# A two-layer LSTM over gathered rows: POOL's gathers at most three steps ahead of PE in the first eight gathered steps of each layer, five after them

## The edit

POOL gets a second bound on how far it may run ahead. In turns 3 to 7 of each layer it waits until PE has ended the step that was gathered three turns earlier; from turn 8 on it waits for the step five turns earlier, as before. Turns 0 to 2 of a layer keep the earlier rule. The ring still has five steps, and nothing waits for landings that didn't before.

```diff
@@ -60,6 +60,7 @@
     HN = N // 2
     XS = len(BY_ONEHOT)
     DEEP = 5
+    LEAD, FILLING = 3, 8
     SLOTS = DEEP * K
     fetched = [(l, t) for l in range(2) for t in range(1, T) if t not in DIRECT]
     TILES = E // P
@@ -432,11 +433,15 @@
 
             pool.memset(eps_col[:, :], EPS).then_inc(eps_ready, 1)
             pool.wait_ge(src_loaded, 16)
+            PER_LAYER = len(fetched) // 2
             for turn, (l, t) in enumerate(fetched):
                 j = turn % DEEP
                 if turn == 0 or fetched[turn - 1][0] != l:
                     pool.wait_ge(table_stored, 16 * K * (l + 1))
-                if turn >= DEEP:
+                lead = LEAD if turn % PER_LAYER < FILLING else DEEP
+                if turn % PER_LAYER >= LEAD:
+                    pool.wait_ge(gates1[1], steps_done(*fetched[turn - lead]))
+                elif turn >= DEEP:
                     pool.wait_ge(gates1[1], steps_done(*fetched[turn - DEEP]))
                 for k in range(K):
                     pool.indirect_dma_start(
```

## What the kernel has to compute

```python
def _lstm_last(seq, wih, whh, bih, bhh):
    n = seq.shape[1]
    h0 = jnp.zeros((n, wih.shape[0] // 4), seq.dtype)
    b = bih + bhh
    def step(carry, x_t):
        h, c = carry
        g = x_t @ wih.T + h @ whh.T + b
        i, f, gg, o = jnp.split(g, 4, axis=-1)
        c = jax.nn.sigmoid(f) * c + jax.nn.sigmoid(i) * jnp.tanh(gg)
        h = jax.nn.sigmoid(o) * jnp.tanh(c)
        return ((h, c), None)
    (h, _), _ = jax.lax.scan(step, (h0, h0), seq)
    return h

def _sage_conv(x, src, wih, whh, bih, bhh, wl, bl, wr):
    n, c = x.shape
    d = src.shape[0] // n            # 33
    msgs = x[src].reshape(n, d, c)
    aggr = _lstm_last(jnp.swapaxes(msgs, 0, 1), wih, whh, bih, bhh)
    return aggr @ wl.T + bl + x @ wr.T
...
h = jax.nn.relu(_sage_conv(x, ..., conv1))
out = _sage_conv(h, ..., conv2)
x = _layernorm(x + out)
...
hr = jnp.einsum('ni,rio->rno', feature, weight)
msg = hr[rel_type, src] * norm[:, None]
h = jax.ops.segment_sum(msg, dst, num_segments=feature.shape[0])
x = _layernorm(x + relu(h))
```

## The kernel as it stood

| what | value |
|---|---|
| time, median of 3 runs (lowest to highest) | 469.57 us (468.87 to 469.94) |
| the profiled execution: its time, its span | 469.55 us, 467.7 us |
| mean granted TensorE clock, share of full speed | 0.997 |
| busy, share of the span: PE, DVE, ACT, POOL | 96%, 81%, 75%, 66% |
| gathers of layer 0 on POOL, first and last start | 14.40 us, 163.94 us |
| gathers of layer 1 on POOL, first and last start | 185.61 us, 335.20 us |
| issue to landing of these gathers, min/median/max | 3.4/3.8/5.7 us |
| POOL per gather: 2 KB rows (L442), 512 B rows (L453) | 995 ns, 993 ns |
| chain that ended last | PE 61%, POOL 19%, issue 8%, DVE 6%, ACT 3%, DMA 2% |

### One profiled run, no edit

One profiled execution on the slowest core, in us unless ns is written; L12 is line 12 of the kernel. 1 busy time (PEld: TensorE's weight loads), 2 busy tenths in 40 slices (PEclk: granted clock), 3 DMA queues, 4 the chain that ended last, 5 costly groups with the idle time before them and its releaser, 6 DMA issues.

```text
span 467.7 us, 9461 instructions
## 1 busy us (share of the span) xinstructions
PE 449.5 (96%) x3446; PEld 343.6 (73%) x3446; DVE 380.4 (81%) x1034; ACT 351.4 (75%) x889; POOL 309.9 (66%) x320
## 2 busy tenths in 40 slices
PE   8999999999999889999999999998899999999994
PEld 2788888888888765888888888887785555555552
DVE  6688888888888765688889898977876999889774
ACT  4788878887878766788878788877865877777762
POOL 1577777777777701777777777777505777777760
PEclk9999999999999999999999999999999999999998
DMA  4877777777778722677776777777602111111210
GB/s 149 274 208 200 220 217 212 221 208 234 218 213 230 212 59 90 194 205 205 204 205 189 204 204 204 203 202 211 192 17 86 51 52 52 51 52 47 56 52 22
DMA packets 28471, 73.93 MB, mean 158 GB/s; under 512 B 6510, under 2 KB 10532, under 8 KB 28426
## 3 DMA queue, kind: packets, MB, share of 16 engines
q0 software_dynamic: 21056, 65.95, 49.0%
q1 hardware_dynamic: 6282, 6.47, 4.7%
q10 hardware_dynamic: 1088, 0.92, 0.7%
HBM read 70.16 MB, written 3.16 MB: 157 GB/s over the span
## 4 chain that ended last, share of the span: by engine, by line
PE 61%; POOL 19%; issue 8%; DVE 6%; ACT 3%; DMA 2%; DVEq 0%; ACTq 0%
PE gates L1064 21%; POOL rows L442 19%; PE gates L1057 14%; PE work L1240 10%; PE gates L1217 3%; PE gates L1233 2%; PE work L1233 2%; DVE msg_full L939 2%; PE work L993 1%; PE gates L1001 1%; DMA rows<-gate_table,src_steps 1%; PE gates L976 1%; DVE rows L929 1%; PE work L983 1%; DVE msg_lo L956 1%
## 5 line engine op out<-in xcount | busy, mean ns | idle before, releaser
L442 POOL DMA_INDIRECT rows<-gate_table,src_steps x232 | 230.9, 995 | 102.9 <-issue 70.1
L1064 PE MATMUL gates<-h_hi,whh_hi 128*128 128x256 f16 x512 | 126.1, 273 | 0.0
L1064 PE MATMUL gates<-h_hi,whh_lo 128*128 128x256 f16 x512 | 125.7, 273 | 0.0
L1057 PE MATMUL gates<-ident,rows 128*128 128x128 f32 x928 | 114.5, 273 | 9.0 <-issue 7.6
L1057 PEld LDWEIGHTS gates<-ident,rows 128*128 128x128 f32 x928 | 103.1, 141 | 14.0 <-issue 9.3
L453 POOL DMA_INDIRECT edge_rows<-msg_table,msg_index x78 | 77.4, 993 | 41.2 <-issue 18.6
L1064 PE MATMUL gates<-h_lo,whh_hi 128*128 128x256 f16 x512 | 98.2, 273 | 0.2 <-DVE h_lo L761 0.2
L505 ACT ACTIVATE h_hi<-h_full 128x256 f16<-128x256 f32 x128 | 53.4, 417 | 46.9 <-DVE h_full L756 46.9
L761 DVE TENSOR_TENSOR h_lo<-h_full,h_hi 128x256 f16<-128x256 f32 x128 | 54.7, 427 | 31.5 <-ACT h_hi L505 22.3
L509 ACT ACTIVATE act_if<-gates 128x512 f32<-128x512 f32 x116 | 68.6, 591 | 7.9 <-PE gates L1064 7.6
L777 DVE TENSOR_TENSOR prod_fc<-act_if,cell 128x256 f32<-128x256 f32 x128 | 54.2, 423 | 14.2 <-ACT act_if L509 9.4
(11 more groups left out here) (158 smaller groups left out, 545.8 us busy)
## 6 DMA issues: line engine op xcount, KB each, us to landing
rows<-gate_table,src_steps POOLq DMA_INDIRECT x232, 3.8
gate_table<-rows SPq DMA_DIRECT2D x8, 256.0 KB, 2.0
edge_rows<-msg_table,msg_index POOLq DMA_INDIRECT x78, 2.5
code<-code_table SPq DMA_DIRECT2D x5, 160.0 KB, 4.2
msg_table<-table_sb SPq DMA_DIRECT2D x4, 192.0 KB, 1.9
code<-code_table SPq DMA_DIRECT2D x5, 128.0 KB, 4.1
whhT<-turned_whh SPq DMA_DIRECT2D x2, 256.0 KB, 3.1
wihT<-turned_wih ACTq DMA_DIRECT2D x1, 256.0 KB, 2.8
```

The lines of the kernel that those rows point to most:

```text
L442: pool.indirect_dma_start(rows[:, j * K + k, :], None, gate_table[l], bass.IndirectOffsetOnAxis(src_steps[:, t, k:k + 1], axis=0)).then_in ...
L1057: pe.matmul(gates[:, h, b, q * HN + k * P:q * HN + (k + 1) * P], rows[:, j * K + 2 * h + k, gate * P:(gate + 1) * P], ident[:, :], is_tran ...
L1064: mm = pe.matmul(gates[:, h, b, q * HN:(q + 1) * HN], w[:, gate * P:(gate + 1) * P], state[:, h, :], start=False, stop=last and q == 1, sk ...
```

## Timing with the edit

The edit cost 0.9% of the run time.

The changed kernel took 475.18 us in the median of 13 runs (473.83 to 477.96), the kernel before 471.19 us (468.74 to 473.27) in 13 runs beside them: a ratio of 1.009, 95% interval 1.0062 to 1.0118, that is 4.2 us more (2.9 to 5.6). The profiled execution took 476.77 us, its span is 475.0 us.

What follows compares the result with a forecast made beforehand. It took POOL's gathers as the slowest stream of both layers (5.2 us a step against PE's 4.57 us), so early delays move each layer's end: 469.6 + 3.7 + 2.4 = 475.7 us, range 474.6 to 476.8.

Steps and rivals of the forecast that it cites:

- the sum: Whole kernel: 469.6 us before, plus added waits of 3.7 us in layer 0 and 2.4 us in layer 1, gives 475.7 us.
- Which turns wait: POOL, both layers: turn 3's step t = 2 is long done, turn 4 waits for t = 4, later turns don't wait.
- How long they last: POOL's waits in front of turn 4: about 3.7 us in layer 0 and about 2.4 us in layer 1.
- the wake-up: In front of turn 4: POOL's restart after PE ends t = 4, included in the 3.7 us (35.13 to 38.70 in layer 0).
- the step that was too large: Both layers: what delays POOL early is never caught up and moves the layer's end, so 3.7 + 2.4 us count in full.
- a pause doesn't make POOL faster: POOL's gathers: 2 KB and 512 B rows take 995 and 993 ns, so DMA engines don't set its pace.
- The strongest rival: POOL's gathers: full queues hold the pace and drain in the pause, both delays given back, 469.5 us; faster 0.02, within 0.2% 0.03.

## Looking back

### Why the prediction was right, and which of its terms was too large

It named 475.7 us with a range of 474.6 to 476.8, chance of slower 0.95; 475.18 us was measured. The direction, the place and the mechanism held, but two errors of the sum met: the increase was put at 6.1 us, and the ratio of 1.009 gives 4.2 us (2.9 to 5.6); and the sum started from 469.57 us, the median of three runs, where 13 runs gave 471.19 us. From 471.19 us the same sum would have given 477.3 us, outside the range: that the time fell inside it was luck.

**The main cause.** Four gathers and their gaps take POOL 5.2 us, a step takes PE 4.57 us, and so POOL is the slowest stream of each layer and has no room in which to catch up. A bound of three steps closes in front of turn 4 of each layer (its fifth gathered step, t = 7), for 4.09 and 2.48 us, and most of that (4.3 of 6.6 us in the profiles) moves the layers' ends. Three measurements show it. With pauses of 8.61 and 7.01 us at the same places the kernel took 13.2 us more (ratio 1.028, 1.0228 to 1.0332). With the same waits and a bound of four, where none closes, it took as long as before (0.9989, 0.9959 to 1.002). And with two gathered steps less in each layer, so that POOL is no longer the slowest, the same pauses lengthened the two layers by 1.0 us in the profile, not by the 4.3 us of the real change; there the times (463.74 and 466.18 us, four runs each) are too spread to say it by themselves.

**Which turns wait.** The prediction read from the timelines that turn 3 finds its step, t = 2, long done, that turn 4 has to wait for t = 4, and that no later turn waits. Exactly these two waits are in the trace, 7.2 us in all with the usual gaps in them. Why it is turn 4 is in two more rows of the kernel before (ACT takes the last gates of t = 2; POOL begins turn 3):

```profile
28.34 0.38 ACT L521 ACTIVATE act_g<-gates 128x256 f32<-128x256 f32 x1
...
29.88 0.94 POOL L442 DMA_INDIRECT rows<-gate_table,src_steps  x1 [0.30 <-issue]
```

Step 3 is not gathered, so from turn 3 to turn 4 the step asked for moves on by two of PE's steps, 10.4 us (28.34 to 38.70), while POOL moves on by one turn, 5.3 us (29.88 to 35.13).

**How long they last.** Forecast 3.7 and 2.4 us, measured 4.09 and 2.48 us. The starting times gave 3.57 and 2.24 us, and the little that was put on top for the wake-up came from no row; the chain shows 0.26 us from PE's end to the gather's start; the rest of the difference in layer 0 is where POOL happened to stand (the profile before had more slow gathers ahead of turn 4).

**How much of it reaches the end: the step that was too large.** The prediction said that what delays POOL early is never caught up, and took all of it. Four profiles have no pause (the kernel before, taken three times, and the one with the bound of four). Over their mean the changed kernel's two streams from first to last gather grew by 3.3 and 2.1 us, 5.4 us of 6.6. The rest, 1.2 us, came back in the gathers themselves, although the prediction had said that a pause doesn't make POOL faster: 229.7 us of busy time and not the 230.8 to 231.2 us of the profiles without a pause, in the same number of gathers. A further 1.1 us came back where a layer ends: the stretches from a layer's last gather to the first gather of what follows were shorter (19.96 and 18.30 us, against means of 20.84 and 18.56). Without the pause PE does not always wait for the very last rows (in one profile they had landed 0.92 us before it took them, in another 0.50), and then POOL's stream isn't what ends the layer; nor does a slow last landing come every time. So the layers grew by 4.3 us. The 2.3 us that are missing are no share of the pause: with pauses of 15.6 us together 2.3 us were missing again (the layers grew by 13.3 us), and with one pause alone 1.8 us (layer 0) and 2.0 us (layer 1). These are single profiles, and the four without a pause differ by 1.6 us. The prediction's term was too large by an allowance of this kind, not by a factor.

Behind the layers the last stage was 0.8 us longer in the changed kernel (114.7 us, and 113.7 to 113.9 without a pause). That stage has no bound of its own, and it took 117.5 us in the kernel with two gathered steps less and no bound of three. It varies with POOL's 78 gathers of message rows, which stand back to back in it: in all ten profiles it is as long as these gathers are busy, and 36.4 to 36.6 us more. They took 77.1 to 77.4 us in the four profiles without a pause, 78.2 us after the change and 81.0 us in the longest, where two single gathers took 2.7 and 3.1 us, where most take 0.95. Why single gathers take longer in one profile than in another stays open.

**The strongest rival.** By the prediction's strongest rival the pace of POOL's gathers is held by full queues, which a pause would drain, and the time would not rise. It is out: after a pause of 8.61 us the next gathers started 1.30 and 1.25 us apart, as before, and the time rose with the pause (13.2 us). The Trainium skill says in "Perfetto Trace Analysis", section "DMA Instruction — SWDGE (GPSIMD)", that the profiled window of such a DMA on POOL ends when its descriptors are written and not when the data have moved. The trace agrees: 0.95 us on POOL and 3.8 us to the landing, and on POOL the same time for rows of 2 KB and of 512 B (995 and 993 ns).

### What to carry to other kernels

Compare the pace of the producer with that of the consumer before bounding the producer's lead: where the producer is slower (5.2 us against 4.57 us a step), the lead from the start is the only buffer of the stage, and a pause early in it is paid at its end. Where the other stream has steps that the bound doesn't count, as with step 3 here, what the bound asks for jumps by two steps from one turn to the next, and that is where it closes; so place it on the timeline turn by turn. Before pricing a change of one per cent, take more than one profile of the kernel before: its start, its last landings and its slow gathers moved single stretches by 1 to 3 us.

### What the runs showed of the hardware that was not expected

**The start.** The first gather started at 14.3 to 17.5 us, in kernels whose start is the same. The difference is on PE. The timeline of PE before the change, and then after it:

```profile
4.77 1.88 PE L976 MATMUL gates<-wihT,xT 128*128 128x512 f32 x4
6.49 1.88 PE L976 MATMUL work<-wihT,xT 128*128 128x512 f32 x4
```

```profile
5.22 3.62 PE L981 MATMUL gates<-wihT,xT 128*128 128x512 f32 x4
8.64 2.86 PE L981 MATMUL work<-wihT,xT 128*128 128x512 f32 x4
```

These first four matmuls took 3.62 and not 1.88 us: one started every 0.85 us and not every 0.43 us, the ratio of the clock's two levels of 2.4 and 1.2 GHz, while the rows of granted clock say 1.00 for both stretches. The second four end 3.13 us later than in the profile before, which is the whole difference between the two first gathers (17.53 and 14.40 us). In two more profiles of the unchanged kernel the same matmuls took 3.48 and 3.46 us. PE did the same work ahead of them in all, from 1.19 us on. "TensorE: Matmul & The Clock Gate" of the Trainium skill says, in "Part 1: The HAM clock gate", that the array starts at 1.2 GHz until activity releases it and that how many matmuls are slow differs from run to run of one kernel. The durations agree (four to seven of the eight are slow in the profiles with a late start, none or hardly one in the two with an early one); that it is the clock is not shown, as its rows read 1.00.

**Slow gathers.** Most gathers of gate rows held POOL for 0.95 us, about a quarter for 1.0 to 1.2 us. Of 60 such slow ones in the profile before, 56 overlap DVE's addition `cell = prod_ig + prod_fc`; of the others only four in ten do. The 122 gathers that overlap one took 1032 ns in the mean, the other 110 took 955 ns (after the change 1024 and 954 ns). "SBUF — State Buffer" of the Trainium skill, section "Who interferes with whom", says that a DVE instruction with two inputs in SBUF, the on-chip memory, contends with a GpSimd instruction that reads SBUF. The trace fits this for the addition alone; DVE's products `prod_ig` and `prod_fc`, which have two such inputs too, overlap slow and other gathers about equally often. Moving the addition away was not tried, so the cause is not shown. It may be a source of what came back, as a pause shifts POOL against DVE; no run shows that either.
